# GpSimd's additions of x moved from odd to even slots of the attention, with the store and the adding DMA of the gate moved along

## What was changed

GpSimd's additions of x, in the groups j = 1 and j = 2, go from behind the low halves of slots 1 and 3 to behind those of slots 4 and 6. The store of the finished gate is issued by SyncE behind the stacking of the maxima of slot 6 and no longer ahead of it. The DMA of GpSimd that adds the second part of the gate goes from slot 2 to slot 4 of j = 3. The number of operations and their sizes stay.

```diff
@@ sync, step(b, j)
             if has(b, j, "q"):
                 stack_up(0, BANK["q"], turn(b, j, "q") + 1, j % 2, 0)
+            if has(b, j, "max0"):
+                stack_max(0, BANK["max0"], turn(b, j, "max0") + 1, (j + 1) % 2)
             if j == 2 and outs:
                 sp.wait_ge(y_done, TT * b)
                 sp.dma_start(out_v[b - 1], gate[:]).then_inc(y_stored, 16)
-            if has(b, j, "max0"):
-                stack_max(0, BANK["max0"], turn(b, j, "max0") + 1, (j + 1) % 2)
             if j == 1 and outs:
                 load_x(b - 1, 3)
             if has(b, j, "k"):
@@ gpsimd, step(b, j)
                 low_probs(GH * g + h, pair)
-                if s == 2 and j == 3:
+                if s == 4 and j == 3:
                     pool.wait_ge(acc_loaded, 16 * (b + 1))
                     pool.dma_start(gate[:], acc2_v[b], accum_op=ALU.add).then_inc(acc_added, 16)
-                if s in (1, 3) and j in (1, 2) and has(b, 1, "x0"):
-                    use = f"x{s - 1}"
+                if s in (4, 6) and j in (1, 2) and has(b, 1, "x0"):
+                    use = f"x{s - 4}"
                     pool.wait_ge(aux_read[BANK[use]], turn(b, j, use) + 1)
-                    result(b - 1, product(j, s - 1)[3])
+                    result(b - 1, product(j, s - 4)[3])
```

## The program it belongs to

```python
xn = _layernorm(x)                       # x: 8 x 512 x 512, f32
qkv = xn @ Wqkv_w.T + Wqkv_b             # 16 heads of 32
attn = softmax(q @ k.T / sqrt(32))       # per head, 512 x 512
s = (attn @ v) @ out_w.T + out_b
g = silu(moe(xn))                        # 32 experts, top 4 of 3 groups, capacity, and a shared expert
out = x + s * g
```

## Where the time went without the edit

| what | value |
|---|---|
| profiled execution | 1525.51 us, span 1523.8 us |
| PE (TensorE matmul) busy | 1442.3 us, 95% |
| DVE (VectorE) busy | 1028.6 us, 68% |
| ACT (ScalarE) busy | 936.2 us, 61% |
| POOL (GpSimd) busy | 977.1 us, 64% |
| `p_lo` on POOL | 256 times, mean 2421 ns |
| addition of x on POOL | 32 times, 1260 / 1295 / 1755 ns (min, median, max) |
| store of the gate (1 MB) | 7 times, issue 428 ns, landing after 4.6 us |
| rows of k, one transfer (128 KB) | landing after 3.2 to 3.3 us |

### Its profile

One profiled execution on the slowest core, in us unless ns is written; L12 is line 12 of the kernel. 1 busy time (PEld: TensorE's weight loads), 2 busy tenths in 40 slices (PEclk: granted clock), 3 DMA queues, 4 the chain that ended last, 5 costly groups with the idle time before them and its releaser, 6 DMA issues.

```text
span 1523.8 us, 23337 instructions
## 1 busy us (share of the span) xinstructions
PE 1442.3 (95%) x7524; PEld 1158.6 (76%) x7524; DVE 1028.6 (68%) x1674; ACT 936.2 (61%) x1281; POOL 977.1 (64%) x590
## 2 busy tenths in 40 slices
PE   3999999998999999899999999999999999999986
PEld 2777777777888888766777777777778778778764
DVE  6776666532343222588788788888788887887784
ACT  3433333323555444377867877878778778778775
POOL 1444444444665764477688688687787687787775
PEclk9999999998999999999999999999999999999998
DMA  8244444627999996436446356346337347256243
GB/s 285 106 164 166 166 165 165 263 74 243 341 328 319 272 280 157 81 58 165 80 115 154 67 140 148 67 119 149 73 111 169 59 122 161 49 147 136 59 149 83
DMA packets 106365, 234.60 MB, mean 154 GB/s; under 512 B 19632, under 2 KB 20656, under 8 KB 101952
## 3 DMA queue, kind: packets, MB, share of 16 engines
q1 hardware_dynamic: 87344, 203.29, 45.2%
q0 software_dynamic: 18960, 30.52, 10.1%
HBM read 120.98 MB, written 61.97 MB: 120 GB/s over the span
## 4 chain that ended last, share of the span: by engine, by line
PE 78%; DVE 9%; issue 5%; ACT 3%; DMA 2%; POOL 1%; SPq 0%; DVEq 0%; POOLq 0%; ACTq 0%
PE pv L1567 11%; PE gu L617 11%; PE aux L1161 9%; PE gup L906 9%; PE mx L1545 6%; PE sc L1556 6%; PE yp L921 6%; PE aux L1171 6%; PE tp L647 5%; PE aux L1580 4%; DVE neg_max L1428 3%; PE tpe L894 2%; DVE p_hi L1391 2%; ACT probs L1288 2%; PE lgT L577 1%
## 5 line engine op out<-in xcount | busy, mean ns | idle before, releaser
L1505 POOL TENSOR_TENSOR p_lo<-probs,p_hi 128x1024 fp32r<-128x1024 f32 x256 | 619.6, 2421 | 215.0 <-DVE p_hi L1391 137.1
L1288 ACT ACTIVATE probs<-sc 128x1024 f32<-128x1024 f32 x256 | 262.1, 1024 | 112.9 <-PE sc L1556 107.9
L1428 DVE TENSOR_REDUCE neg_max<-mx 128x2 f32<-128x1024 f32 x256 | 311.3, 1216 | 11.1 <-PE mx L1545 9.2
L1567 PE MATMUL pv<-p_hi,v_cols 128*96 128x512 f32 x512 | 204.0, 398 | 4.4 <-POOL p_lo L1505 4.2
L1567 PE MATMUL pv<-p_lo,v_cols 128*96 128x512 f32 x512 | 202.6, 396 | 0.0
L1391 DVE CAST p_hi<-probs 128x1024 fp32r<-128x1024 f32 x144 | 131.3, 911 | 92.0 <-ACT probs L1288 85.1
L1545 PE MATMUL mx<-k_stack,q_stack 96*128 96x512 f32 x512 | 165.7, 405 | 16.4 <-DVE neg_max L1428 15.6
L1556 PE MATMUL sc<-q_stack,k_stack 98*128 98x512 f32 x512 | 166.4, 406 | 8.1 <-ACT probs L1288 6.2
L275 POOL DMA_INDIRECT slot_table<-entry,slot_no x128 | 127.8, 999 | 43.7 <-issue 43.7
L788 POOL DMA_INDIRECT acc_rows<-ys,tokens x64 | 94.8, 1482 | 89.4 <-ACT ys L852 65.1
L906 PEld LDWEIGHTS gup<-xt,raw_gu 128*128 128x128 f32 x1024 | 144.5, 198 | 5.6 <-issue 2.2
(11 more groups left out here) (196 smaller groups left out, 3072.7 us busy)
## 6 DMA issues: line engine op xcount, KB each, us to landing
raw_gu<-in_W_gate_dram SPq DMA_DIRECT2D x32, 512.0 KB, 5.3
raw_gu<-in_W_up_dram SPq DMA_DIRECT2D x32, 512.0 KB, 8.2
raw_dn<-in_W_down_dram SPq DMA_DIRECT2D x32, 512.0 KB, 9.0
q_stack<-q_hi SPq DMA_DIRECT2D x128, 128.0 KB, 3.2
k_stack<-k_hi SPq DMA_DIRECT2D x128, 128.0 KB, 3.2
xT_hi<-xT SPq DMA_DIRECT2D x9, 1024.0 KB, 4.9
xT_lo<-xT SPq DMA_DIRECT2D x9, 1024.0 KB, 8.8
xin<-in_x_dram SPq DMA_DIRECT2D x8, 1024.0 KB, 8.3
```

Of the source, the lines that this page charges most:

```text
L1288: act.activation(probs[pair][:], sc[:], ACT.Exp, scale=SCALE).then_inc(exp_done, 1)
L1428: dve.tensor_reduce(neg_max[h // 2][:, h % 2, 2 * tp:2 * tp + 2], mx[:], AX.X, ALU.max, negate=True).then_inc(mx_read, 1)
L1505: pool.tensor_tensor(p_lo[pair][:], probs[pair][:], p_hi[pair][:].bitcast(F32), ALU.subtract).then_inc(plo_done, 1)
L1567: last = pe.matmul(pv[h % 2][0:VW, :], v_cols[c // 2][:, 2 * pair + n, (c % 2) * 2 + h // 2, first:first + 3, :] .rearrange("p b d -> p (b ...
```

## A guess before measuring

The prediction took TensorE to set the pace where the change acts. Up to 7 x 1.25 = 8.8 us returned, less a new wait of 0.5 us per batch, gave net 7 x 0.75 = 5.3 us: 1521.8 us, range 1514 to 1531.

## Timing with the edit

Slower: a run takes 4.0% more time than it did.

The changed kernel took 1587.59 us (median of 4 runs, 1584.61 to 1589.69), the kernel before 1526.35 us beside it: a ratio of 1.0402, 95% interval 1.0387 to 1.0417. It is 61 us slower, where the prediction had 5 us faster.

What follows compares the result with a forecast made beforehand.

Steps and rivals of the forecast that it cites:

- the additions in front of the even slots' casts: Slots 1 to 5 of j = 2: VectorE's cast takes 1.78 us, elsewhere 0.74; about 1.25 us per batch to win.
- the product for the maxima wait some 0.5 us per batch for the rows of k: Rows of k queue behind the store, which waits for the addition in slot 6: new wait of 0.5 us per batch.
- k 1.5 us later: Rows of k behind the store come 1.5 us later; before, they land 1.4 us ahead of the product of maxima.
- the group j = 1 give nothing: Additions of group j = 1: it showed no loss before the change and should give nothing.
- Its sign of a slower end: k landing 2 us or more too late and j = 1 losing half a microsecond: 8.8 us slower, about 1536 us.

## Review

### Why the prediction was wrong

The change made the kernel 61 us slower, 1526.35 to 1587.59 us, and the main cause is a part of it that the prediction put at nothing and gave no reason for: the 1 MB DMA that adds the second part of the gate went from slot 2 to slot 4 of the group j = 3. With this one line moved in the kernel before, and everything else left, the time was 1566.58 us, 40.7 us more; with this one line put back in the changed kernel it was 1542.59 us, 45 us less. This is the step that failed: the prediction's sum has no term for this transfer. In slot 4 the transfer is under way when SyncE issues the two 4 KB rows of the maxima in slot 6, the second of them 2.8 us behind it. That one landed only after 8.47 us, TensorE's first score product of the next batch waited 3.7 us for it, and the granted clock fell to 0.50 behind the wait. Together that is 3.69 + 1.63 - 0.25 = 5.07 of the 9.25 us that a batch lost: the wait at the last slot of j = 3, the slow slot behind it, and a little won back in the one after. Before the change the transfer was issued at 1052.19 us, and with its 9.0 us it had landed by about 1061.2, just ahead of those rows, which went out at 1061.50 and 1062.25.

The Trainium skill says on the page "DMA: Bandwidth & Descriptors", in "Issuing engines are not separate DMA queues", that transfers started by SyncE or GpSimd run on the same 16 DMA engines and interleave. This trace agrees that the two share the engines: with GpSimd's transfer under way the DMA engines were 90% busy from 1087.60 to 1098.84 us, and SyncE's small transfer landed at its end. Whether they interleave in between it does not show.

Step by step:

- The prediction had the additions in front of the even slots' casts cost 1.25 us per batch, at slots 1 to 5 of j = 2. The place and the size were right: slot 5 became 1.26 us shorter. That this is won for the batch was wrong. When only the two additions of j = 2 were moved to slots 2 and 4, slot 5 gave 1.11 us and slot 6 took 0.93 us back, and the kernel took 1523.81 us, a ratio of 0.9993 (0.9983 to 1.0003). The cast of slot 6 then ran into the low half of slot 5 (1.53 us in place of 0.83), and `norm`, another instruction of VectorE, into the addition (1.59 us in place of 0.68). The forecast put the wait down to the pair of cast and addition alone.
- It had the product for the maxima wait some 0.5 us per batch for the rows of k, behind the store. The mechanism was right, its size was not: 2.66 us at slot 1 of j = 3 and 0.53 us in the slot behind it, 3.2 us per batch. The mis-sized term is the way from the end of the last addition to the issue of the last rows of k. With k 1.5 us later it comes to 1040.66 + 1.5 - 1040.44 = 1.7 us in the prediction; it measured 2.84 us, as the store's own issue took 0.43 us and the two issues behind it 2.06 us in place of 1.28. Nor did the estimate price what follows a wait: of the 2.66 us, 1.7 us was the wait in the batch looked at, and 0.74 us a projection behind it at a granted clock of 0.50.
- It had the group j = 1 give nothing. It cost: SyncE's loads of x wait for those additions and stand ahead of the rows of q and k and the load of xT in its order, so the rows of the maxima of j = 2 were issued 1.5 us later against TensorE and its slot 3 took 1.90 us more. With the additions of j = 1 put back (and the adding DMA in its old slot) this wait was gone, though 0.53 us of it came back at slot 6, and that kernel took 1540.81 us, only 1.8 us less than with the adding DMA alone put back.
- Its sign of a slower end, about 1536 us, was k landing 2 us late and half a microsecond lost in j = 1. So it named the second largest of the three waits, foresaw some loss from j = 1, and left out the largest.

What the late last addition costs was not cured by issuing the store later. With the store issued behind the rows of k, the wait for k fell by 2.4 us, but the next gate's load, which waits for the store to land, pushed the rows of the maxima back, and their product waited 2.37 us more; that kernel took 1542.36 us, no better. With the adding DMA and the additions of j = 1 both back, 1540.81 - 1525.91 = 14.9 us of the loss are left. They are laid to how late in j = 2 the last addition ends: the chain of that kernel goes from the addition through the store and the rows of k to the product that waits, and in the kernel with the last addition in slot 4 no product waited for a transfer. That kernel also had the store in its old place, so the two were not told apart by a run.

Left open is how the DMA engines divide their time between the adding DMA and the small rows. That the two land together was seen, and that the small one's issue on SyncE took 2.86 us in place of 0.67; whether the small ones stand behind the large one in an engine's order or only share its pace was not tried.

### What to carry to other kernels

Moving an operation of an engine with idle time also moves what is released by it: follow each semaphore that it raises through the in-order queue of transfers behind it, down to the first product that needs one of them, and compare issue plus landing with that need. A large transfer should be placed by what else is issued while it is under way, not by when its own result is needed; here two slots made a 4 KB transfer 8.47 us long. And a wait that one slot loses is only won if the next slot's chain was not about to wait for the same engine.

### What the runs showed that was not expected

VectorE waits for GpSimd not only in its casts. With the additions of j = 2 in slots 2 and 4, `norm`, a product of two operands in SBUF, took 1.59 us behind the start of an addition of GpSimd, and 0.68 us in the same place of the kernel before; `ctx_lo` took 1.75 us behind the start of a low half, and 0.73 us at its shortest; the maxima, read from PSUM, where TensorE leaves its products, kept their 1.21 us. The Trainium skill states this on the page "SBUF — State Buffer", in "Who interferes with whom": a VectorE instruction with two inputs in SBUF contends with a GpSimd instruction that reads SBUF, and whichever starts later waits. The trace agrees with the numbers of `norm` and `ctx_lo`.

A wait of 3.7 us cost 1.63 us more behind it, since the granted clock went to 0.50 for the following products; the mean clock of the changed kernel is 0.974, of the kernel before 0.987.
